# Sums over d in a recommendation tower: float32 matmuls on two row tiles with a masked diagonal made on chip, against rounded pairs and a diagonal laid by transfers; four operands a row against five

## The chip, the core and the metric

The kernel runs on one core of one Trainium2 chip. The metric is the device time of one execution in microseconds (us). Before the change it is 268.33 us, the median of 3 runs (268.19 to 268.42).

## The reference

Each of 512 samples looks up 39 embeddings of 16 floats (D = 16, index d). A cross network then combines them in two layers, sums over d, and three dense layers follow:

```python
e = jnp.stack([tbl_0[ids[:, 0]], ..., tbl_38[ids[:, 38]]], axis=1)      # (512, 39, 16)
h = e; outs = []
for W in (W0, W1):                                  # W0: 128 x 39*39, W1: 128 x 39*128
    Wr = W[:, :, 0].reshape(Hout, 39, Hk)
    h = jnp.einsum('bfd,bqd,hfq->bhd', e, h, Wr)    # (512, 128, 16)
    outs.append(h)
z = jnp.sum(jnp.concatenate(outs, axis=1), axis=2)  # (512, 256)
h = jnp.concatenate([z, dense_ctx], axis=1)         # (512, 272)
h = jnp.maximum(h @ W_top1 + b_top1, 0.0)           # 512 wide
h = jnp.maximum(h @ W_top2 + b_top2, 0.0)           # 256 wide
y = h @ W_top3
```

## The kernel before, in words

The batch runs in 16 blocks of 32 samples; a block has 512 columns, one for each pair of sample and d. Four blocks make a chunk of 128 samples. Blocks are software-pipelined, and every engine has its order written out by hand in a function `step(n, ...)`; semaphores with running counts tie the engines together.

For a block, in the order of the data:

- **Gathers.** GpSimd fetches 32 of the fields by indirect DMA (`gather`, 8 a block). The other 7 are looked up by matmuls with one-hot columns, which VectorE makes (`one_hot_columns`, in steps 0 to 4 alone; `look_up` on TensorE).
- **Stack.** ScalarE and VectorE split each embedding into three bfloat16 parts, and a VectorE transpose (`stack_parts`, tile `stack`) puts the parts of all fields on partitions, with 512 columns.
- **Layer 1.** `place_middle` and `place_outer` are matmuls of `stack` with 0/1 matrices (`select_sb`). They put, on each of 128 rows, one operand in `turn_ps` and four in `outer_ps`: five a row ("bowties": two triples that share an operand). `multiply` (VectorE) forms three products for each half h, `take_hi` (ScalarE) and `take_lo` (VectorE) split them into two float32r parts, and `layer_hi`, `layer_lo`, `layer_squares` accumulate 19 matmuls of 512 columns with the weights in `h1_ps`. The product of each half with h = 1 needs a second copy, `keep_outer(h=1)`, from PSUM.
- **Sums over d.** Layer 2 summed over d is, for each sample, a product of the 128 rows of h1 with its 39 embeddings (and a row of ones for layer 1's own sum: SLOTS = 40), contracted over d. `turn` transposes h1 on TensorE into `turn_ps` (4 groups of 128 columns; a group is 8 samples by 16 d on the partitions). `place_rows` makes the embeddings in the same layout, four matmuls of 40 columns. So that one matmul does 8 samples, its moving operand is a block diagonal, `diag`, of 8 x 40 = 320 columns. Before the change ScalarE and VectorE write a high and a low float32r part of the rows (`take_rows_hi`, `take_rows_lo`), and 8 DMAs a block lay them on the diagonal (`place_diagonal` on SyncE's queue, in tiles zeroed once). h1 too is split in two parts, on ScalarE (`take_h1t_hi`) and VectorE (`take_h1t_lo`). `sum_over_d` then runs three matmuls for each of four groups, all four in one PSUM bank, `sums_ps`, so each group waits for ScalarE to copy out the one ahead (`keep_sums`).
- **Layer 2 and the top.** `z2` contracts the sums of a chunk with W1: 39 float32 matmuls of 128 columns, 13 in each of three steps (`some_z2`; 6, 2 and 5 of them at three places of a step). The fourth step of a chunk has the dense layers instead (`top1`, `top2`, `top3`). The last chunk has its own end, `last_step`.

Two lines show how the sums wait and how `between(g)` puts other work of TensorE between them:

```python
if g:
    pe.wait_ge(sums_ready, GROUPS * n + g)
```

## Time and profile before

| | |
|---|---|
| median of 3 runs | 268.33 us (268.19 to 268.42) |
| profiled execution | 268.42 us |
| its span, first to last instruction | 266.6 us |
| TensorE, matmuls | 217.9 us busy, 82% |
| VectorE | 193.7 us busy, 73% |
| ScalarE | 176.5 us busy, 66% |
| TensorE clock granted, mean | 0.91 |

The profiled time is 1.8 us over the span; what lies between is start and end of the program. A matmul's record ends later than the next one starts, as matmuls are pipelined: the spacing of starts is the rate, the record's length is the latency. A float32 matmul stands in the trace as two matmul instructions, a float32r or bfloat16 one as one. The clock is 1.00 at 2.4 GHz and 0.50 at 1.2 GHz.

### The profile page before, as it was taken

How to read it: one execution, taken by the hardware profiler on the slowest of the kernel's cores; microseconds unless marked ns; L12 is line 12 of the kernel's file. 1: busy time of each engine (PE TensorE's matmuls, PEld its weight loads, DVE VectorE, ACT ScalarE, POOL GpSimd, SP SyncE). 2: the span in 40 equal slices, each digit the busy share in tenths (PEclk: the TensorE clock that was granted, in tenths of full speed). 3: DMA queues.
4: the chain of work that ended last, by engine and by line, in shares of the span. 5: the costliest groups of instructions: out<-in, count | busy, mean ns of one | idle time of the engine just before them, and what ended most of it. 6: DMA issues, size and time to landing. Idle time of an engine off the chain costs nothing.

```text
span 266.6 us, 4190 instructions
## 1 busy us (share of the span) xinstructions
PE 217.9 (82%) x1424; PEld 171.5 (64%) x1424; DVE 193.7 (73%) x281; ACT 176.5 (66%) x332; POOL 135.6 (51%) x132
## 2 busy tenths in 40 slices
PE   0545842948949769499999999999999999999996
PEld 0232521636636547278788787878787787889994
DVE  2884966986796869858989978898987789871200
ACT  2933624774736827568898887888888788886303
POOL 3777877777787777874777865776000000000000
PEclk9975975695986968989999999999999999999999
DMA  6641871100111010110101110111100000000000
GB/s 211 190 98 18 281 300 17 21 7 11 34 25 17 9 32 9 18 25 5 33 15 29 22 21 19 19 28 14 28 13 19 9 18 15 10 25 3 2 0 0
DMA packets 14937, 11.14 MB, mean 42 GB/s; under 512 B 8451, under 2 KB 13955, under 8 KB 14788
## 3 DMA queue, kind: packets, MB, share of 16 engines
q1 hardware_dynamic: 10100, 8.36, 10.5%
q0 software_dynamic: 4096, 1.06, 4.4%
q10 hardware_dynamic: 720, 1.46, 1.7%
q8 instruction: 11, 0.18, 0.3%
q14 instruction: 10, 0.08, 0.1%
HBM read 7.88 MB, written 0.01 MB: 30 GB/s over the span
## 4 chain that ended last, share of the span: by engine, by line
PE 61%; DVE 20%; ACT 7%; issue 6%; DMA 5%; SPq 1%; ACTq 0%; DVEq 0%
PE top_ps L868 8%; PE h_ps L818 8%; PE h_ps L819 8%; DVE one_hot L361 6%; PE outer_ps L807 6%; PE h_ps L825 6%; DVE stack L425 5%; PE sums_ps L855 4%; PE h_ps L1000 3%; PE sums_ps L857 3%; PE sums_ps L856 3%; PE top_ps L894 2%; ACT products_hi L541 2%; PE turn_ps L841 2%; DVE products L438 2%
## 5 line engine op out<-in xcount | busy, mean ns | idle before, releaser
L326 POOL DMA_INDIRECT emb<-table,rows_sb x128 | 135.4, 1058 | 49.2 <-issue 37.3
L449 DVE TENSOR_TENSOR products_lo<-products,products_hi 128x1024 fp32r<-128x1024 f32 x64 | 58.8, 956 | 11.1 <-ACT products_hi L541 11.1
L541 ACT ACTIVATE products_hi<-products 128x1024 fp32r<-128x1024 f32 x64 | 52.6, 849 | 7.1 <-DVE products L438 7.1
L541 ACT ACTIVATE sums<-sums_ps 128x320 f32<-128x320 f32 x61 | 45.6, 748 | 14.9 <-PE sums_ps L857 14.9
L438 DVE TENSOR_TENSOR products<-outer_ps,kept 128x1024 f32<-128x1024 f32 x32 | 38.8, 1212 | 17.9 <-ACT kept L541 15.6
L818 PE MATMUL h_ps<-products_hi,w_hi 128*128 128x512 f32 x96 | 43.3, 451 | 0.6 <-ACT products_hi L541 0.6
L819 PE MATMUL h_ps<-products_hi,w_lo 128*128 128x512 f32 x96 | 39.6, 412 | 0.0
L868 PEld LDWEIGHTS top_ps<-sums,w_sb 128*128 128x128 f32 x234 | 29.9, 194 | 4.1 <-issue 2.5
L868 PE MATMUL top_ps<-sums,w_sb 128*128 128x128 f32 x234 | 31.8, 281 | 0.9 <-issue 0.9
L807 PE MATMUL outer_ps<-stack,select_sb 128*128 128x512 bf16 x64 | 24.0, 467 | 8.2 <-DVE dense_hl L528 6.6
L825 PE MATMUL h_ps<-products_lo,w_hi 128*128 128x512 f32 x96 | 28.2, 402 | 0.7 <-DVE products_lo L449 0.7
L855 PE MATMUL sums_ps<-diag,h1t_hi 128*128 128x320 f32 x60 | 24.1, 402 | 3.5 <-ACT sums L541 2.7
L774 PE MATMUL top_ps<-hot_parts,one_hot 128*128 128x48 bf16 x232 | 13.0, 204 | 16.4 <-DVE one_hot L361 15.5
L541 ACT ACTIVATE kept<-outer_ps 128x512 f32<-128x512 f32 x32 | 18.9, 591 | 10.8 <-PE outer_ps L807 6.0
L818 PEld LDWEIGHTS h_ps<-products_hi,w_hi 128*128 128x128 f32 x96 | 19.5, 204 | 6.3 <-issue 1.9
L774 PEld LDWEIGHTS top_ps<-hot_parts,one_hot 128*128 128x128 bf16 x232 | 9.7, 109 | 21.3 <-DVE one_hot L361 12.9
L440 DVE TENSOR_TENSOR products<-kept 128x512 f32<-128x512 f32 x32 | 21.9, 685 | 0.0
L819 PEld LDWEIGHTS h_ps<-products_hi,w_lo 128*128 128x128 f32 x96 | 19.4, 202 | 3.6
L825 PEld LDWEIGHTS h_ps<-products_lo,w_hi 128*128 128x128 f32 x96 | 17.8, 194 | 4.2 <-DVE products_lo L449 1.2
L425 DVE STREAM_TRANSPOSE stack<-parts 128x512 bf16<-128x512 bf16 x16 | 17.8, 1110 | 2.5 <-DMA parts<-hot_sb 2.0
L856 PE MATMUL sums_ps<-diag,h1t_lo 128*128 128x320 f32 x60 | 18.6, 310 | 0.0
L857 PE MATMUL sums_ps<-diag,h1t_hi 128*128 128x320 f32 x60 | 18.6, 310 | 0.0
(116 smaller groups left out, 323.5 us busy)
## 6 DMA issues: line engine op xcount, KB each, us to landing
diag<-emb_rows SPq DMA_DIRECT2D x128, 20.0 KB
w_sb<-w SPq DMA_DIRECT2D x1, 2496.0 KB, 11.2
emb<-table,rows_sb POOLq DMA_INDIRECT x128
wtop_sb<-wtop SPq DMA_DIRECT2D x2, 512.0 KB, 3.8
parts<-hot_sb SPq DMA_DIRECT2D x48, 7.0 KB
hot_all<-rows_dram SPq DMA_DIRECT2D x1, 672.0 KB, 6.4
sums<-hot_table ACTq DMA_DIRECT2D x1, 464.0 KB, 4.3
sums<-w_ab ACTq DMA_DIRECT2D x1, 448.0 KB
```

The source lines that it names most:

```text
L326: nc.gpsimd.indirect_dma_start(emb[k][:, j, :], None, table, bass.IndirectOffsetOnAxis(ap=rows_sb[:, n, j:j + 1], axis=0),).then_inc(gathe ...
L425: nc.vector.transpose(stack[k % 2][:], parts[k % CHUNK_BLOCKS][:].rearrange("p c d -> p d c")) \
L438: nc.vector.tensor_tensor(products[h][:, PIECES[0], :], second, others, ALU.mult) \
L449: nc.vector.tensor_tensor(products_lo[h][:, tiles, :], products[h][:, tiles, :], products_hi[h][:, tiles, :].bitcast(F32), ALU.subtract).t ...
L541: return nc.scalar.activation(out_, in_, ACT.Copy)
L807: last = nc.tensor.matmul(outer_ps[:, a, :], select_sb[:, 1 + a, :], s, start=True, stop=True)
L818: nc.tensor.matmul(h1_ps[:], w0_hi[:, w, :], hi, start=(w == 0), stop=False)
L819: nc.tensor.matmul(h1_ps[:], w0_lo[:, w, :], hi, start=False, stop=False)
L825: last = nc.tensor.matmul(h1_ps[:], w0_hi[:, PER_HALF * h + t, :], products_lo[h][:, t, :], start=False, stop=False)
L855: nc.tensor.matmul(out_, h1t_hi[:, g, :], hi, start=True, stop=False)
L856: nc.tensor.matmul(out_, h1t_lo[:, g, :], hi, start=False, stop=False)
L868: last = nc.tensor.matmul(top_ps[:, 0:CHUNK], w1_sb[:, f, :], sums[:, c % 2, f, :], start=(f == 0), stop=(f == FIELDS - 1))
```

## The change

The sums over d are computed from float32 operands as they are: h1's transpose is copied once (`h1t`), and `diag` is float32. A matmul now takes 64 partitions, 4 samples of 16 d (PER_TILE = 4), so its diagonal has 4 x 40 = 160 columns; the partitions 0 to 63 and 64 to 127 are two row tiles of TensorE's array, and their matmuls write two PSUM banks. `spread_rows` (VectorE) makes the whole diagonal of a block, 128 x 640, in one multiplication of the rows in PSUM, read four times, with a 0/1 mask from a small table, `masks_sb`; the 8 DMAs, the zeroing and both splits go. A row of layer 1 holds four operands a, b, c, d ("quadruples") and all six products of them, where it held five operands and two triples: `place_outer` runs three matmuls a block, not four, the half h = 1 multiplies by an operand that stays in PSUM, and ScalarE's second copy can start once the first product is formed. The columns of a block are ordered by sample and then d (they were by d and then sample), so VectorE's transpose writes with a step of 16 elements where it wrote in sequence. The squares' parts are picked by masks (`scalar_tensor_tensor` on all 128 partitions) where slices of partitions picked them.

```diff
-OPERANDS = 5
-HALVES = (((0, 2), (1, 2), (0, 1)), ((0, 4), (3, 4), (0, 3)))
+OPERANDS = 4
+HALVES = (((0, 2), (1, 2), (0, 1)), ((0, 3), (1, 3), (2, 3)))
...
+        masks_sb = sb("masks_sb", [P, PER_TILE + 2], F32)
+        diag = [sb(f"diag{i}", [P, PER_TILE, GROUPS * SLOTS], F32) for i in range(2)]
...
-        sums_ps = psum("sums_ps", [P, 512], F32)
+        sums_ps = psum("sums_ps", [P, 2, 512], F32)
...
+            sp.dma_start(masks_sb[:], masks).then_inc(select_loaded, DMAS_IN)
...
-            def place_diagonal(n, k):
-                sp.wait_ge(rows_lo_ready, n + 1)
-                for b in range(GROUP):
-                    rows = slice(b, P, GROUP)
-                    sp.dma_start(diag[k % 2][rows, b].bitcast(F32),
-                                 emb_rows[k % 2][rows].bitcast(F32)) \
-                        .then_inc(diag_placed[k % 2], DMAS_IN)
...
-                nc.vector.transpose(stack[k % 2][:],
+                nc.vector.transpose(stack[k % 2][:].rearrange("p b d -> p d b"),
...
-            def take_rows_lo(n, k):
-            def take_h1t_lo(n):
+            def spread_rows(n, k):
+                dve.wait_ge(rows_done, n + 1)
+                if n > 1:
+                    dve.wait_ge(sums_done, SUMS * (n - 1))
+                rows = emb_rows_ps[:, None, :].broadcast_to([P, PER_TILE, GROUPS * SLOTS])
+                mine = masks_sb[:, 0:PER_TILE, None].broadcast_to([P, PER_TILE, GROUPS * SLOTS])
+                nc.vector.tensor_tensor(diag[k % 2][:], rows, mine, ALU.mult).then_inc(diag_ready, 1)
...
-            def take_rows_hi(n, k, half, first):
-            def take_h1t_hi(n):
+            def take_h1t(n):
...
-                for a in range(2 * h, 2 * h + 2):
+                for a in ((0, 1), (2,))[h]:
...
-                for g in range(GROUPS):
-                    if g:
-                        pe.wait_ge(sums_ready, GROUPS * n + g)
-                    nc.tensor.matmul(out_, h1t_hi[:, g, :], hi, start=True, stop=False)
-                    nc.tensor.matmul(out_, h1t_lo[:, g, :], hi, start=False, stop=False)
-                    nc.tensor.matmul(out_, h1t_hi[:, g, :], lo, start=False, stop=True) \
-                        .then_inc(sums_done, 1)
-                    between(g)
+            def sums_of(k, phase, out_):
+                for g in range(2):
+                    for r in range(ROW_TILES):
+                        rows = slice(64 * r, 64 * r + 64)
+                        cols = slice((2 * phase + g) * SLOTS, (2 * phase + g + 1) * SLOTS)
+                        last = nc.tensor.matmul(
+                            out_[r][:, g * PER_TILE * SLOTS:(g + 1) * PER_TILE * SLOTS],
+                            h1t[rows, 2 * phase + g, :], diag[k % 2][rows, :, cols], start=True, stop=True)
+                        if g:
+                            last.then_inc(sums_done, 1)
...
+                for phase in range(2):
+                    if phase:
+                        pe.wait_ge(sums_ready, SUMS * n + 2)
+                    sums_of(k, phase, [sums_ps[:, i, 0:SUM_COLS] for i in range(2)])
+                    between(phase)
```

The order of the engines moves with it. On TensorE, in the second half of a step that has z2 matmuls (a row that stands for float32 matmuls counts each once), there stood before:

```order
L856 MATMUL sums_ps<-diag,h1t_lo 128x320
L857 MATMUL sums_ps<-diag,h1t_hi 128x320
L825 MATMUL h_ps<-products_lo,w_hi 128x512 x3
L868 MATMUL top_ps<-sums,w_sb 128x128 x2
L855 MATMUL sums_ps<-diag,h1t_hi 128x320
L856 MATMUL sums_ps<-diag,h1t_lo 128x320
L857 MATMUL sums_ps<-diag,h1t_hi 128x320
L795 MATMUL turn_ps<-place_sb,stack 128x40 x4
L868 MATMUL top_ps<-sums,w_sb 128x128 x5
L855 MATMUL sums_ps<-diag,h1t_hi 128x320
```

and with the change there stands, from the last matmul of `layer_hi` on to `place_outer` of the next step:

```order
L796 MATMUL h_ps<-products_hi,w_lo 128x512
L802 MATMUL h_ps<-products_lo,w_hi 128x512 x3
L852 MATMUL top_ps<-sums,w_sb 128x128 x2
L827 MATMUL sums_ps<-diag,h1t 128x160 x4
L770 MATMUL turn_ps<-place_sb,stack 128x40 x4
L852 MATMUL top_ps<-sums,w_sb 128x128 x5
L809 MATMUL h_ps<-squares_hl,w_hi 128x512
L784 MATMUL outer_ps<-stack,select_sb 128x512
```

Four groups of three matmuls, apart from each other, became two clusters of four (the other one stands ahead of `layer_hi` of h = 1), and the matmul of `place_outer` for h = 1 stands alone.

On VectorE one step from transpose to transpose was before:

```order
L425 STREAM_TRANSPOSE stack<-parts 128x512
L438 TENSOR_TENSOR products<-outer_ps,kept 128x1024
L440 TENSOR_TENSOR products<-kept 128x512
L470 TENSOR_TENSOR h1t_lo<-turn_ps,h1t_hi 128x512
L449 TENSOR_TENSOR products_lo<-products,products_hi 128x1024
...
L411 TENSOR_TENSOR rest<-emb,parts 128x128
L463 TENSOR_TENSOR emb_rows<-turn_ps,emb_rows 128x160
L416 TENSOR_TENSOR parts<-rest,parts 128x128
```

and is with the change:

```order
L414 STREAM_TRANSPOSE stack<-parts 128x16x32
L429 TENSOR_TENSOR products<-outer_ps,kept 128x1024
L431 TENSOR_TENSOR products<-outer_ps,kept 128x512
L440 TENSOR_TENSOR products_lo<-products,products_hi 128x1024
...
L400 TENSOR_TENSOR rest<-emb,parts 128x128
L458 TENSOR_TENSOR diag<-turn_ps,masks_sb 128x640
L405 TENSOR_TENSOR parts<-rest,parts 128x128
```

The split of h1 is gone, and in the place of the split of the rows (160 elements a partition) stands the spreading of the rows (640).

On ScalarE the middle of a step was before:

```order
L541 ACTIVATE products_hi<-products 128x1024
L541 ACTIVATE sums<-sums_ps 128x40x8
L541 ACTIVATE products_hi<-products 128x512
L541 ACTIVATE parts<-emb 128x128
L631 ACTIVATE top_sb<-top_ps,b_sb 128x128 x2
L541 ACTIVATE sums<-sums_ps 128x40x8
L541 ACTIVATE emb_rows<-turn_ps 128x160
```

and is with the change:

```order
L526 ACTIVATE products_hi<-products 128x1024
L526 ACTIVATE sums<-sums_ps 128x40x2x4
L526 ACTIVATE products_hi<-products 128x512
L526 ACTIVATE parts<-emb 128x128
L614 ACTIVATE top_sb<-top_ps,b_sb 128x128 x2
L526 ACTIVATE sums<-sums_ps 128x40x2x4
```

The third copy of the sums still stands between the two pieces of `take_hi` of the next block; the copy of the rows behind the fourth is gone.

## Rows read from the trace of the kernel before

**Rows 1.** The page: busy time by engine, and the granted clock in 40 slices.

```profile
PE 217.9 (82%) x1424; PEld 171.5 (64%) x1424; DVE 193.7 (73%) x281; ACT 176.5 (66%) x332; POOL 135.6 (51%) x132
...
PEclk9975975695986968989999999999999999999999
```

**Rows 2.** Busy time by stretch: one early block, then four late ones.

```profile
core 0: us, PE busy (x) PEld busy (x) DVE busy (x) ACT busy (x) POOL busy (x), PEclk, DMA share, GB/s
75.79:93.88 18.09, 13.32 (x102) 9.72 (x102) 14.74 (x22) 10.23 (x20) 13.82 (x15) 0.81 0.11 18
174.92:222.84 47.92, 46.66 (x296) 38.55 (x295) 41.13 (x57) 40.49 (x82) 7.97 (x8) 1.00 0.08 18
```

**Rows 3.** Timeline of TensorE, one late block: start us, us, then the instructions.

```profile
187.39 0.61 PE L807 MATMUL outer_ps<-stack,select_sb 128*128 128x512 bf16 x2 [0.18 <-DVE stack L425]
...
191.99 0.31 PE L855 MATMUL sums_ps<-diag,h1t_hi 128*128 128x320 f32 x1
192.14 0.31 PE L856 MATMUL sums_ps<-diag,h1t_lo 128*128 128x320 f32 x1
...
192.42 0.85 PE L825 MATMUL h_ps<-products_lo,w_hi 128*128 128x512 f32 x3
193.12 0.60 PE L868 MATMUL top_ps<-sums,w_sb 128*128 128x128 f32 x4
193.48 0.39 PE L855 MATMUL sums_ps<-diag,h1t_hi 128*128 128x320 f32 x1
193.71 0.31 PE L856 MATMUL sums_ps<-diag,h1t_lo 128*128 128x320 f32 x1
...
198.65 0.60 PE L807 MATMUL outer_ps<-stack,select_sb 128*128 128x512 bf16 x2 [0.28 <-DVE stack L425]
```

**Rows 4.** Timelines of ScalarE and VectorE in the same block.

```profile
194.21 0.77 ACT L541 ACTIVATE sums<-sums_ps 128x320 f32<-128x320 f32 x1
194.76 0.64 ACT L541 ACTIVATE products_hi<-products 128x512 fp32r<-128x512 f32 x1
...
196.55 0.34 ACT L541 ACTIVATE emb_rows<-turn_ps 128x160 fp32r<-128x160 f32 x1
```

```profile
194.26 1.87 DVE L449 TENSOR_TENSOR products_lo<-products,products_hi 128x1024 fp32r<-128x1024 f32 x2 [0.41 <-ACT products_hi L541]
196.04 0.29 DVE L411 TENSOR_TENSOR rest<-emb,parts 128x128 f32<-128x128 f32 x1
196.92 0.33 DVE L463 TENSOR_TENSOR emb_rows<-turn_ps,emb_rows 128x160 fp32r<-128x160 f32 x1 [0.59 <-ACT emb_rows L541]
197.16 0.28 DVE L416 TENSOR_TENSOR parts<-rest,parts 128x128 bf16<-128x128 f32 x1
197.48 1.12 DVE L425 STREAM_TRANSPOSE stack<-parts 128x512 bf16<-128x512 bf16 x1
```

**Rows 5.** Timeline of TensorE in the last step: float32 matmuls, and narrow ones (128*1).

```profile
249.94 1.06 PE L996 MATMUL outer_ps<-sums,wtop_sb 128*128 128x128 f32 x8
250.93 0.60 PE L903 MATMUL top_ps<-top_sb,wtop_sb 128*1 128x128 f32 x4
251.46 8.97 PE L1000 MATMUL h_ps<-sums,w_sb 128*128 128x128 f32 x78
```

**Rows 6.** Groups by line, shapes apart: count, busy us, mean ns.

```profile
L438 DVE TENSOR_TENSOR products<-outer_ps,kept 128x1024 f32<-128x1024 f32 x32 | 38.8, 1212 | 17.9 <-ACT kept L541 15.6 <-issue 2.2
L470 DVE TENSOR_TENSOR h1t_lo<-turn_ps,h1t_hi 128x512 fp32r<-128x512 f32 x16 | 11.0, 686 | 6.6 <-ACT h1t_hi L541 6.6
L976 PE MATMUL outer_ps<-dense_hl,wtop_dense_hl 96*128 96x128 f32 x4 | 0.6, 282 | 0.0
```

**Rows 7.** Timeline of TensorE: an early block at 1.2 GHz, and the last step's dense matmuls.

```profile
81.74 1.03 PE L807 MATMUL outer_ps<-stack,select_sb 128*128 128x512 bf16 x2
82.56 1.06 PE L841 MATMUL turn_ps<-ident_sb,h_sb 128*128 128x128 f32 x4
...
244.41 0.64 PE L976 MATMUL outer_ps<-dense_hl,wtop_dense_hl 96*128 96x128 f32 x4
```

More of the change, by code:

```diff
@@ L123, in dlrm_cin_tower @@
         rest = sb("rest", [P, PER_QUAD, D], F32)
-        stack = [sb(f"stack{i}", [P, D, BLOCK], BF16) for i in range(2)]
+        stack = [sb(f"stack{i}", [P, BLOCK, D], BF16) for i in range(2)]
         kept = [sb(f"kept{i}", [P, 3, COLS], F32) for i in range(2)]
@@ L182, in dlrm_cin_tower @@
         gathered = [sem(f"gathered{i}") for i in range(CHUNK_BLOCKS)]
-        diag_placed = [sem(f"diag_placed{i}") for i in range(2)]
         y_stored = sem("y_stored")
@@ L488, in early_step @@
                 take_lo(n + 1, 0, False)
-                take_rows_lo(n + 1, n + 1)
+                spread_rows(n + 1, n + 1)
             def step(n, k, more=2):
@@ L509, in step @@
                 if more:
-                    take_rows_lo(n + 1, k + 1)
+                    spread_rows(n + 1, k + 1)
                 if more > 1:
@@ L521, in _ @@
             take_lo(0, 0, True)
-            take_rows_lo(0, 0)
+            spread_rows(0, 0)
             for n in range(EARLY):
@@ L557, in keep_outer @@
             def keep_outer(n, k, h, first):
-                act.wait_ge(outer_done, 2 * n + h + 1)
-                if not first:
-                    act.wait_ge(product_ready, 4 * (n - 1))
-                copy(kept[k % 2][:, 1 + h, :], outer_ps[:, 2 * h, :]).then_inc(outer_ready, 1)
+                if h == 0:
+                    act.wait_ge(outer_done, 2 * n + 1)
+                    if not first:
+                        act.wait_ge(product_ready, 4 * (n - 1))
+                else:
+                    act.wait_ge(product_ready, 4 * n + 1)
+                copy(kept[k % 2][:, 1 + h, :], outer_ps[:, h, :]).then_inc(outer_ready, 1)
             def take_hi(n, h, first, pieces=(0, 1)):
@@ L591, in keep_middle @@
                 copy(kept[k % 2][:, 0, :], turn_ps[:]).then_inc(middle_ready, 1)
-            def take_rows_hi(n, k, half, first):
-                act.wait_ge(rows_done, n + 1)
-                if not first:
-                    act.wait_ge(diag_placed[k % 2], DIAG_DMAS * half)
-                copy(emb_rows[k % 2][:, 0].rearrange("p g f -> p (g f)"), emb_rows_ps) \
-                    .then_inc(rows_hi_ready, 1)
             def keep_h1(n, first):
@@ L690, in step @@
                 keep_sums(n - 1, k - 1, sums_c, [3])
-                if more:
-                    take_rows_hi(n + 1, k + 1, half, False)
                 if more > 1:
@@ L793, in place_rows @@
                 for g in range(GROUPS):
[L794 removed]
+                    rows = group(stack[k % 2], g)
                     last = nc.tensor.matmul(turn_ps[:, g * SLOTS:(g + 1) * SLOTS], rows, place_sb[:],
@@ L960, in between @@
                         some_z2(2)
-                sum_over_d(n - 1, k - 1, half, between)
+                sum_over_d(n - 1, k - 1, between)
                 layer_squares(n)
@@ L1094, in place_bowties, with quadruples @@
[L1094 to L1109 removed]
+def quadruples():
+    shifts = range(FIELDS - 3)
+    rows = [[i, (i + 2) % 36, (i + 10) % 36, (i + 17) % 36] for i in shifts]
+    rows += [[i, (i + 3) % 36, (i + 14) % 36, (i + 23) % 36] for i in shifts]
+    for i in shifts:
+        row = [i, (i + 1) % 36, (i + 5) % 36, 36 + i % 3]
+        rows.append(row[::-1] if i < 9 else row)
+    for i in range(6):
+        g = [i + 6 * j for j in range(6)]
+        rows += [[g[0], g[1], g[2], g[3]], [g[1], g[0], g[4], g[5]], [g[2], g[3], g[4], g[5]]]
+    return rows + [[36, 37, 38, 0]]
@@ L1112, in shape_constants, with place_rows_of_squares @@
+def place_rows_of_squares(operands):
+    kinds = {}
+    for f in range(FIELDS):
+        for kind, r in zip(("hi", "weights_lo", "lo"), [r for r, row in enumerate(operands) if row[0] == f]):
+            kinds[r] = (f, kind)
+    assert len(kinds) == 3 * FIELDS
+    return kinds
 def shape_constants(table_rows, operands):
@@ L1123, in use_row @@
             for a in range(OPERANDS):
-                select[row, a, r] = operands[r][a] == f
+                select[row, a, r] = r < len(operands) and operands[r][a] == f
     for i in range(QUADS):
@@ L1176 @@
                 w0_ab[r, t] = w0[:, a, b]
-                if a != b:
-                    w0_ba[r, t] = w0[:, b, a]
+                w0_ba[r, t] = w0[:, b, a]
     assert len(done) == PAIRS
-    for r, f in squares.items():
+    masks = np.zeros((P, PER_TILE + 2), np.float32)
+    for r in range(P):
+        masks[r, r // D % PER_TILE] = 1.0
+    for r, (f, kind) in squares.items():
         w0_ab[r, TILES] = w0[:, f, f]
+        masks[r, PER_TILE] = -1.0 if kind == "lo" else 0.0
+        masks[r, PER_TILE + 1] = -1.0 if kind == "weights_lo" else 0.0
     id_data = np.stack([ids, size, last, first_row], axis=1)
```

209 lines of the change are left out of this document (77 added, 132 removed).

## The prediction

> **What bounds the kernel now.** I read the page first: TensorE is busy for 82% of the span and VectorE for 73% [rows 1]. The mean mixes two stages, so next come the stretches. In an early block (18.09 us) no engine is full, and the clock is 0.81: one-hot columns on VectorE and look-ups on TensorE stand in series. In four late blocks (47.92 us, 12.0 each) TensorE is busy for 46.66 us at clock 1.00, VectorE for 41.13 and ScalarE for 40.49 [rows 2]. The clock's slices show 9 without a break from about 120 us on [rows 1]: the nine blocks behind the last one-hot columns run in the late manner.
>
> Then the timeline of one late block, from the first matmul of `place_outer` at 187.39 to the same one at 198.65: 11.26 us, in which TensorE idles 0.28 us, behind VectorE's transpose [rows 3]. So two things are near-equal: TensorE's own work (about 11.0 us) and a ring that runs over TensorE, ScalarE and VectorE and closes in the transpose. The change must be costed on both.
>
> **Rates of TensorE.** Three 512-column float32r matmuls take 193.12 - 192.42 = 0.70 us, 0.233 each; one of 320 columns 0.15 [rows 3]. Float32 stands as two instructions: 78 of 128 columns take 8.97 us, less 0.28 for the last one's tail, over 77: 0.113 each [rows 5]. A record outlasts its spacing by 0.31 - 0.15 = 0.16 us [rows 3]; that is the way to the end. Where narrow matmuls (128*1) stand between wide ones there is a toll: eight at 0.113 are 0.90, but the next starts after 0.99; four are 0.45, but the next starts after 0.53. So 0.085 us each time the tile shape changes [rows 5]. The same toll stands where float32 hands over to float32r with no change of tile: 193.71 - 193.48 = 0.23 for a matmul of 0.15 [rows 3].
>
> **The sums on TensorE.** Before, 12 x 0.147 = 1.76 us a block. After, 8 float32 matmuls of 160 columns are 16 instructions; at 0.113 for 128 columns, 160 take 0.14. The trace of before has no two row tiles side by side, so a cluster of eight instructions is bounded from both sides:
> - nothing overlaps: 8 x 0.14 = 1.12 us;
> - a pair overlaps fully, and the weight loads too: 4 x 0.14 = 0.56; if the second tile starts behind the first one's first instruction, 5 x 0.14 = 0.70;
> - between them, streams overlap but each weight load takes its turn. A row gives the turn: four float32r matmuls of 128 columns start over 0.64 - 0.28 = 0.36 us, 0.12 apart [rows 6, 7], though their columns alone would need 0.147 x 128 / 320 = 0.06. So a load needs about 0.11. Eight are 0.88; with the last stream half behind its load, 0.92.
>
> I take 0.92, as it is the one limit that a row shows. Two clusters: 1.84 us. Every cluster is entered and left by a change of tile, four tolls; the toll between z2 and the third sum of before goes with them, the other handovers from float32 stay: net three, +0.25 us. One outer matmul less: -0.22. TensorE's work then grows by 0.08 + 0.25 - 0.22 = 0.11 us a late block.
>
> A rule of the Trainium skill stands against the change here (TensorEngine Tiling (Array Packing), Key Properties): changing the tiling mode drains TensorE. The trace agrees that something is paid, at 0.085 and not at a whole tail of 0.16; at 0.16 the four tolls would put some 0.3 us more on each block, 2.7 us on nine, and the sum would be 275.4, still inside the range below.
>
> **The ring.** With the change it runs, from `place_outer` of a block:
> - TensorE: two outer 0.43, nine matmuls of layer 1 at 0.233 (2.10), middle 0.22: 2.75;
> - first cluster with two tolls 1.09: 3.84; nine more of layer 1 and four z2 instructions at 0.11: 6.39;
> - second cluster to its sixth instruction, where the third sum is whole: toll 0.085, 0.71, tail 0.16: 7.35;
> - ScalarE: the third copy, whose next starts 0.55 later, and the second piece of `take_hi`, 0.64, queued behind it [rows 4]: 8.54;
> - VectorE: second piece of `take_lo`, from ScalarE's end at 195.40 to 196.04, 0.64; `take_rest` 0.25; `spread_rows` 0.75; `take_third` 0.32; transpose and start of TensorE, 197.48 to 198.65, 1.17 [rows 3, 4]: 11.67 us.
>
> `spread_rows` is not in the trace: 640 elements lie between the PSUM rows of 512 (0.686) and 1024 (1.212) [rows 6], so 0.82 long and about 0.75 until the next starts. Before, 0.24 of it was paid for `take_rows_lo` and 0.59 for the wait on ScalarE's `emb_rows` [rows 4], and the wait goes. What makes the ring longer is that the third sum sits at the end of a cluster behind all of layer 1 and z2, and ScalarE does not start `take_hi`'s second piece before it. So 11.67 - 11.26 = +0.41 us a block, more than TensorE's +0.11; the ring decides. In nine blocks: +3.7 us.
>
> **Hidden or small.** The split of h1 (0.686) leaves VectorE early in the ring, where `take_lo` then waits for ScalarE instead: nothing. The second copy of `outer_ps` moves ahead of need. Diagonal DMAs go; no wait of a late block ends on one: nothing. Squares on 128 partitions have as many elements a partition: nothing; should the masked form be dearer, the wait on ScalarE (0.41 [rows 4]) covers it. The copies of the sums read as before and write runs of four floats where they wrote singles: 0.55 down to 0.35 each at best, -0.2 us a block; I leave them. The early blocks lose one outer matmul at 1.2 GHz, (82.56 - 81.74) / 2 = 0.41 us [rows 7], and gain the cluster and tolls, at half clock: +0.1 each, five blocks, +0.5. At the start one more DMA is issued ahead of the ids (+0.4), and VectorE spreads rows of 640 where it made 160 (twice +0.5), against the h1 split and ScalarE's copy ahead of the first products (-1.2): +0.2. The end pays 16 instructions for 12 but has two banks more: 0.
>
> **Sum.** 266.6 + 3.7 + 0.5 + 0.2 = 271.0 of span, and 1.8 around it (268.42 - 266.6): 272.8. The profiled run is 0.1 over the median: **272.7 us**.
>
> **Rivals.**
> - *Faster: pairs overlap and loads too.* Cluster 0.56 to 0.70: the ring falls by twice 0.22 or more, less 0.08 as the sixth instruction comes early: at 0.63 it is about 11.15, -0.1 us a block; TensorE's own work falls by 0.5 to 10.5. With copies of the sums at 0.35, 10.95. So nine blocks give -1 to -3, early ones -0.5 to -1: 266.5 (264 to 268). For it: TensorE's load records overlap matmul records everywhere. Against: the 0.12 spacing. It decides once a cluster takes under 0.7. The Trainium skill (TensorE: Matmul & The Clock Gate, Part 3) says that matmuls on different row groups start 4 ns apart; no row here can show it.
> - *Slower still: the tiles do not overlap.* Cluster 1.12: the ring grows by another 0.20 + 0.13 to 12.0, +0.74 a block, 6.7 in nine; in early ones two clusters at half clock cost 0.6, 3.0 more: 279. For it: two instructions to a matmul, in order, the second of which blocks the other tile's first.
> - *The transpose slows.* It wrote in sequence and takes 1.12 us for 512 elements [rows 4]; a step of 32 bytes on writing may add half. It closes the ring: +0.5 in 14 of the blocks, +7: 279.5. Against: it reads with such a step already, so the rate may be set there.
>
> **Chances.** Loads in turn (272.7): 0.36. Full overlap: 0.32. No overlap: 0.20. Slow transpose: 0.12. A measurement of this kernel can tell about 0.2% (0.5 us). The forecast's own case spans 269.5 to 276 (tolls of 0 to 0.16, cheaper copies); its faster tail and a part of the full overlap fall within 0.2% of before. Faster 0.32, same 0.08, slower 0.60. With both signs likely, the range runs from the faster rival's middle to the slower ones': 264.5 to 280.
>
> **What would show it.** In the profile after: starts of the 16 instructions in a cluster (0.14 apart for no overlap, 0.11 for loads in turn, pairs together for full overlap); the matmul before and behind a cluster 0.085 late; a wait of ScalarE's third `sums` copy on TensorE, then of VectorE's `products_lo` on ScalarE, then of TensorE's `outer_ps` on `stack`; transposes at 1.1 us and 11.7 us apart; `diag` at 0.82. The prediction fails if late blocks are not bounded by this ring, or if the early blocks move by more than 0.5 us each, since their clock hangs on when TensorE idles.

## The result, and the profile after

The changed kernel takes **283.71 us** (median of 4 runs, 282.91 to 284.83), beside 268.26 us for the kernel before on the same chip (267.35 to 268.42): a ratio of 1.0586, 95% interval 1.0538 to 1.0635. The forecast was 272.7 us, with a range of 264.5 to 280.0. Slower was right; the size, and with it the range, was not. The profiled execution took 284.83 us, of which 283.0 are the span.

The page after, its busy times, and three of its groups (count | busy us, mean ns | idle before, and what ended it):

```profile
PE 209.7 (74%) x1456; PEld 160.5 (57%) x1472; DVE 209.6 (74%) x265; ACT 155.2 (55%) x314; POOL 133.0 (47%) x132
...
L414 DVE STREAM_TRANSPOSE stack<-parts 128x512 bf16<-128x512 bf16 x16 | 38.1, 2379 | 3.1 <-DMA parts<-hot_sb 2.5
L784 PE MATMUL outer_ps<-stack,select_sb 128*128 128x512 bf16 x34 | 12.9, 468 | 30.4 <-DVE stack L414 23.1
L526 ACT ACTIVATE sums<-sums_ps 128x320 f32<-128x320 f32 x61 | 26.5, 435 | 15.5 <-PE sums_ps L827 14.0
```

Against [rows 1] TensorE is busy for 8 us less, ScalarE for 21 us less, and the kernel is slower all the same; VectorE is busy for 16 us more, though two kinds of its splits are gone. The row of L414 says why: sixteen transposes take 38.1 us, 2.38 each. The same groups on the page before:

```profile
L425 DVE STREAM_TRANSPOSE stack<-parts 128x512 bf16<-128x512 bf16 x16 | 17.8, 1110 | 2.5 <-DMA parts<-hot_sb 2.0
L541 ACT ACTIVATE sums<-sums_ps 128x320 f32<-128x320 f32 x61 | 45.6, 748 | 14.9 <-PE sums_ps L857 14.9
```

So the change doubled one VectorE instruction (1.110 to 2.379 us) and cut one of ScalarE (0.748 to 0.435 us). TensorE now waits 23.1 us for `stack`.

By stretch, with the columns of [rows 2]: an early block, a late one, and four late ones, each from one start of the transpose to another:

```profile
79.81:99.37 19.56, 13.21 (x104) 9.49 (x105) 15.79 (x20) 9.28 (x19) 15.00 (x15) 0.74 0.08 8
187.09:199.57 12.48, 10.74 (x75) 8.58 (x75) 11.21 (x14) 8.72 (x18) 7.47 (x8) 1.00 0.07 8
174.60:225.93 51.33, 44.81 (x302) 35.47 (x306) 45.07 (x53) 36.47 (x78) 15.70 (x15) 1.00 0.04 5
```

Four late blocks took 47.92 us with TensorE busy for 46.66 [rows 2]; now they take 51.33 with TensorE busy for 44.81. TensorE is no longer nearly full: a ring decides. (A ring is a chain of waits over several engines that comes back to where it began, so that one turn of it sets the time of a block.) Its members in the late block, first on TensorE (start us, us, then the instruction, and in brackets the idle time before it and its releaser):

```profile
189.53 0.60 PE L784 MATMUL outer_ps<-stack,select_sb 128*128 128x512 bf16 x2 [1.67 <-DVE stack L414]
...
192.07 0.39 PE L762 MATMUL turn_ps<-stack,select_sb 128*128 128x512 bf16 x1
192.39 0.81 PE L827 MATMUL sums_ps<-diag,h1t 64*128 64x160 f32 x8
193.14 0.51 PE L795 MATMUL h_ps<-products_hi,w_hi 128*128 128x512 f32 x1
193.48 0.39 PE L796 MATMUL h_ps<-products_hi,w_lo 128*128 128x512 f32 x1
...
195.34 0.61 PE L852 MATMUL top_ps<-sums,w_sb 128*128 128x128 f32 x4
195.88 0.81 PE L827 MATMUL sums_ps<-diag,h1t 64*128 64x160 f32 x8
```

then on ScalarE:

```profile
196.72 0.44 ACT L526 ACTIVATE sums<-sums_ps 128x320 f32<-128x320 f32 x1 [1.01 <-PE sums_ps L827]
197.05 0.62 ACT L526 ACTIVATE products_hi<-products 128x512 fp32r<-128x512 f32 x1
```

and on VectorE, where it closes:

```profile
187.09 2.38 DVE L414 STREAM_TRANSPOSE stack<-parts 128x512 bf16<-128x512 bf16 x1
...
197.71 0.69 DVE L440 TENSOR_TENSOR products_lo<-products,products_hi 128x512 fp32r<-128x512 f32 x1 [0.69 <-ACT products_hi L526]
...
198.52 0.82 DVE L458 TENSOR_TENSOR diag<-turn_ps,masks_sb 128x640 f32<-128x640 f32 x1
...
199.57 2.38 DVE L414 STREAM_TRANSPOSE stack<-parts 128x512 bf16<-128x512 bf16 x1
```

The three waits in brackets are those that the forecast named: ScalarE's third copy on TensorE, `products_lo` on ScalarE, `outer_ps` on `stack`. The ring is the forecast one. From start to start its sections add up like this (a toll is the extra time that TensorE takes where the tile shape changes):

| section of the ring | forecast us | measured us | difference |
|---|---|---|---|
| transpose and start of TensorE (187.09 to 189.53) | 1.17 | 2.44 | +1.27 |
| outer, nine of layer 1, middle, toll (to 192.39) | 2.84 | 2.86 | +0.02 |
| first cluster (to 193.14) | 1.00 | 0.75 | -0.25 |
| nine of layer 1, four z2, toll (to 195.88) | 2.64 | 2.74 | +0.10 |
| second cluster until the third sum is taken (to 196.72) | 0.87 | 0.84 | -0.03 |
| third copy, second piece of `take_hi` (to 197.71) | 1.19 | 0.99 | -0.20 |
| VectorE up to the next transpose (to 199.57) | 1.96 | 1.86 | -0.10 |
| sum | 11.67 | 12.48 | +0.81 |

One row is off by more than a quarter of a microsecond, and it is the transpose. What the edit does to it is in the diff: `stack` was `[P, D, BLOCK]` and is `[P, BLOCK, D]`, with the transpose writing through `rearrange("p b d -> p d b")`. It goes through the 512 elements in the same order as before, but two elements in a row now land 16 bf16 = 32 bytes apart.

### The profile page after: what moved, and what is told of

Its sections match the earlier page's. It is cut to its first block, busy times and chain, and to the rows that moved or that the text cites. A ratio compares the mean times of both kernels' runs of the same rounds, so it can differ in the third digit from the quotient of the medians.

```text
span 283.0 us, 4111 instructions
## 1 busy us (share of the span) xinstructions
PE 209.7 (74%) x1456; PEld 160.5 (57%) x1472; DVE 209.6 (74%) x265; ACT 155.2 (55%) x314; POOL 133.0 (47%) x132
## 4 chain that ended last, share of the span: by engine, by line
PE 52%; DVE 20%; issue 6%; ACT 4%; another core or an unknown queue 1%; DVEq 0%; ACTq 0%
DVE stack L414 12%; PE h_ps L795 9%; PE sums_ps L827 8%; PE h_ps L796 8%; PE h_ps L802 7%; PE top_ps L852 4%; PE outer_ps L784 3%; PE h_ps L980 3%; DVE one_hot L348 3%; ACT products_hi L526 2%; PE top_ps L878 2%; PE turn_ps L818 2%; DVE diag L458 2%; DVE parts L405 1%; DVE rest L400 1%
## 5 line engine op out<-in xcount | busy, mean ns | idle before, releaser
L313 POOL DMA_INDIRECT emb<-table,rows_sb x128 | 132.8, 1038 | 63.4 <-issue 37.0
L440 DVE TENSOR_TENSOR products_lo<-products,products_hi 128x1024 fp32r<-128x1024 f32 x64 | 59.7, 958 | 20.7 <-ACT products_hi L526 20.7
L429 DVE TENSOR_TENSOR products<-outer_ps,kept 128x1024 f32<-128x1024 f32 x32 | 40.7, 1273 | 15.3 <-ACT kept L526 9.7
L795 PE MATMUL h_ps<-products_hi,w_hi 128*128 128x512 f32 x96 | 45.0, 469 | 1.0 <-ACT products_hi L526 1.0
L414 DVE STREAM_TRANSPOSE stack<-parts 128x512 bf16<-128x512 bf16 x16 | 38.1, 2379 | 3.1 <-DMA parts<-hot_sb 2.5
L784 PE MATMUL outer_ps<-stack,select_sb 128*128 128x512 bf16 x34 | 12.9, 468 | 30.4 <-DVE stack L414 23.1
L526 ACT ACTIVATE sums<-sums_ps 128x320 f32<-128x320 f32 x61 | 26.5, 435 | 15.5 <-PE sums_ps L827 14.0
L827 PE MATMUL sums_ps<-diag,h1t 64*128 64x160 f32 x248 | 25.2, 322 | 0.0
L795 PEld LDWEIGHTS h_ps<-products_hi,w_hi 128*128 128x128 f32 x96 | 19.6, 205 | 9.7 <-issue 5.3
L827 PEld LDWEIGHTS sums_ps<-diag,h1t 64*128 64x128 f32 x248 | 17.8, 186 | 7.1 <-issue 5.9
L348 DVE TENSOR_TENSOR one_hot<-hot_all,hot_rows_of_tile 128x1024 bf16<-128x1024 int16 (+1 forms) x28 | 18.8, 731 | 0.1
L784 PEld LDWEIGHTS outer_ps<-stack,select_sb 128*128 128x128 bf16 x48 | 4.2, 107 | 25.8 <-DVE stack L414 15.6
```

The lines of the kernel that those rows point to most:

```text
L313: nc.gpsimd.indirect_dma_start(emb[k][:, j, :], None, table, bass.IndirectOffsetOnAxis(ap=rows_sb[:, n, j:j + 1], axis=0),).then_inc(gathe ...
L348: nc.vector.tensor_tensor(one_hot[t % RING][:, 0:tiles, :], samples.broadcast_to([P, tiles, CHUNK]), hot_rows_of_tile[:, 0:tiles, :], ALU. ...
L414: nc.vector.transpose(stack[k % 2][:].rearrange("p b d -> p d b"), parts[k % CHUNK_BLOCKS][:].rearrange("p c d -> p d c")) \
L429: nc.vector.tensor_tensor(products[h][:, PIECES[0], :], second.broadcast_to([P, 2, COLS]), others[:, 0:2, :], ALU.mult).then_inc(product_r ...
L440: nc.vector.tensor_tensor(products_lo[h][:, tiles, :], products[h][:, tiles, :], products_hi[h][:, tiles, :].bitcast(F32), ALU.subtract).t ...
L526: return nc.scalar.activation(out_, in_, ACT.Copy)
```

## The experiments

**Theory:** the write step of the transpose is the whole loss, and the rest of the change costs or brings a few microseconds. **Rivals:** the float32 sums, the spreading of the rows and the dearer squares cost it; or the operation slows by its read and write steps together.

### The changed kernel with a transpose that writes runs of four

```
-        stack = [sb(f"stack{i}", [P, BLOCK, D], BF16) for i in range(2)]
+        stack = [sb(f"stack{i}", [P, BLOCK // PER_TILE, D, PER_TILE], BF16) for i in range(2)]
...
-                nc.vector.transpose(stack[k % 2][:].rearrange("p b d -> p d b"),
+                nc.vector.transpose(stack[k % 2][:].rearrange("p t d j -> p d t j"),
...
-        masks[r, r // D % PER_TILE] = 1.0
+        masks[r, r % PER_TILE] = 1.0
```

> The changed kernel with one edit: a block's columns are ordered by tile of four samples, d, sample in the tile, so the transpose writes runs of four bfloat16 (8 bytes) where it wrote single elements 32 bytes apart; the masks follow. Theory A (the step on writing is what doubled the transpose to 2.38 us, and the transpose closes the ring): the transpose falls to 1.1 to 1.5 us, late z2 blocks from 12.48 to about 11.2 to 11.6 us, the time from 283.7 to 265 to 271. Rival B (the write pattern is not the cause, or the ring has another member as long): transpose or block length stay, time over 279.

Measured: **265.97 us** (264.83 to 267.3), ratio to the kernel before 0.9896 (0.9839 to 0.9952); before was 269.11 in these runs. The columns of a tile of four samples now run (d, sample) instead of (sample, d), so four written elements are neighbours; the same number of instructions on every engine. Its group of transposes, and one block from transpose to transpose:

```profile
L414 DVE STREAM_TRANSPOSE stack<-parts 128x512 bf16<-128x512 bf16 x16 | 17.8, 1111 | 2.6 <-DMA parts<-hot_sb 2.0
```

```profile
184.37 1.11 DVE L414 STREAM_TRANSPOSE stack<-parts 128x512 bf16<-128x512 bf16 x1
...
195.57 1.11 DVE L414 STREAM_TRANSPOSE stack<-parts 128x512 bf16<-128x512 bf16 x1
```

The transpose is back at 1.11 us and the block falls from 12.48 to 11.20 us, by 1.28: the transpose's 1.27 one for one, as a member of a ring should give. That holds for three of every four late blocks: between starts of the transpose they take 12.50, 12.48, 13.89 and 12.49 us in the changed kernel and 11.23, 11.21, 12.62 and 12.22 here, so the fourth gives only 0.27; what bounds that one was not followed. The kernel falls by 17.7 us, 1.1 a block on average. ScalarE still waits 0.95 us for the third sum.

### The kernel before with the slow transpose alone

```
-        stack = [sb(f"stack{i}", [P, D, BLOCK], BF16) for i in range(2)]
+        stack = [sb(f"stack{i}", [P, BLOCK, D], BF16) for i in range(2)]
...
-                nc.vector.transpose(stack[k % 2][:],
+                nc.vector.transpose(stack[k % 2][:].rearrange("p b d -> p d b"),
...
-                    rows = slice(b, P, GROUP)
+                    rows = slice(b * D, (b + 1) * D)
```

> The kernel before with one part of the change alone: columns ordered by sample and then d, so that the transpose writes with a step of 32 bytes; groups of eight samples in sequence, the diagonal's DMAs and the copies of the sums follow. Sums, splits, transfers and five operands stay. Theory A: transpose 2.4 us in place of 1.1, in the ring of 16 blocks, so +1.3 us a block less what cheaper copies of the sums (0.75 to about 0.45 us each) give back: 280 to 288. Rival B (the two clusters of sums or the masked diagonal are what costs): within 2 us of before, 268.

Measured: **283.0 us** (282.12 to 284.15), ratio 1.0514 (1.0458 to 1.057). Five operands, the splits, the diagonal transfers and the twelve float32r sums all stay; only the order of the columns is that of the change. Its transposes and its copies of the sums:

```profile
L425 DVE STREAM_TRANSPOSE stack<-parts 128x512 bf16<-128x512 bf16 x16 | 38.1, 2382 | 3.0 <-DMA parts<-hot_sb 2.5
L541 ACT ACTIVATE sums<-sums_ps 128x320 f32<-128x320 f32 x61 | 26.7, 437 | 22.3 <-PE sums_ps L857 21.8
```

This one edit gives the time of the whole change within 1 us (283.0 and 283.7). It also shows the second effect of the order of the columns: a copy of the sums, which in the kernel before writes single floats 16 bytes apart, now writes runs and takes 0.44 instead of 0.75 us.

### The two effects of the column order taken apart, in the kernel before

```
-        stack = [sb(f"stack{i}", [P, D, BLOCK], BF16) for i in range(2)]
+        stack = [sb(f"stack{i}", [P, BLOCK // 4, D, 4], BF16) for i in range(2)]
...
-                    rows = slice(b, P, GROUP)
+                    rows = slice(b // 4 * 64 + b % 4, (b // 4 + 1) * 64, 4)
...
-            at = (k % CHUNK_BLOCKS) * BLOCK + g
-            return (sums[:, c % 2, :, at:at + BLOCK - GROUPS + 1:GROUPS],
+            at = (k % CHUNK_BLOCKS) * BLOCK + g * GROUP
+            return (sums[:, c % 2, :, at:at + GROUP],
```

> The kernel before with one edit: the columns of stack and of h1 run in tiles of four samples (tile, d, sample), so that a group of 128 columns is contiguous, the transpose writes runs of four bf16 and the sums are copied in runs of eight samples. Five operands, splits, diagonal transfers and twelve float32r sums stay. It is the partner of the run with four operands and runs of four (266.0 us): what lies between the two is the rest of the change (float32 sums on two row tiles, masked diagonal, four operands) at an equal transpose. Theory (copies of the sums lie beside the ring of before): transposes 1.11 us, sums copies 0.44 instead of 0.75 us, time 267 to 269 us, so that the rest of the change is worth 1 to 3 us. Rival (ScalarE's copies are on the ring of before, 0.3 us each once or twice a block): 262 to 265 us, and then the rest of the change costs time.

Measured: **262.35 us** (261.44 to 262.58), ratio 0.9739 (0.9706 to 0.9773), before 269.27. The expected 267 to 269 missed: I had the copies of the sums beside the ring, and the time is the one that the rival with these copies on the ring gave. Groups, and four late blocks by the columns of [rows 2]:

```profile
L541 ACT ACTIVATE sums<-sums_ps 128x320 f32<-128x320 f32 x61 | 26.7, 437 | 20.9 <-PE sums_ps L857 20.6
...
L425 DVE STREAM_TRANSPOSE stack<-parts 128x512 bf16<-128x512 bf16 x16 | 17.9, 1116 | 2.4 <-DMA parts<-hot_sb 1.9
```

```profile
158.96:205.40 46.44, 45.58 (x291) 37.97 (x294) 41.07 (x57) 37.15 (x82) 16.03 (x16) 1.00 0.09 20
170.91:181.91 11.00, 10.93 (x71) 9.20 (x72) 10.23 (x14) 8.84 (x20) 7.76 (x8) 1.00 0.14 25
```

A block of 11.26 us became one of 11.00 in which TensorE is busy for 10.93: now it is TensorE that bounds it, at the 11.0 us that the prediction had worked out as its own work.

With this run the three effects have prices. Before to this one: -6.9 us (269.27 to 262.35). The copies of the sums are the likely main part, which is not shown: 61 of them fall by 18.9 us in all, and in a late block `take_hi` starts 0.33 us behind the third where it was 0.55. The matmuls of L841 and L795, which take their columns one beside the other now, fall too, from 17.3 to 15.8 us in all; no run here parts the two. This one to the kernel before with the slow transpose: +20.7 us (262.35 to 283.0), 1.29 a block on average, for the write step of the transpose. And the rest of the change (float32 sums, masked diagonal, four operands): +0.7 where the transpose is slow (283.0 to 283.7), +3.6 where it is fast (262.35 to 265.97). The kernels of such a difference ran on up to three occasions, with the kernel before at 268.26, 269.11 and 269.27; so about 1 us of each is open.

### Operations by themselves

This run leaves the computation out. It repeats single instructions on 128 partitions, four times each, with the write and read steps set one at a time:

```
 strided = parts[:].rearrange("p c d -> p d c")
 transpose(w_flat[:].rearrange("p (d b) -> p d b", d=D), strided)
 transpose(w_runs4[:].rearrange("p (t d j) -> p d t j", d=D, j=4), strided)
 transpose(w_step16[:].rearrange("p (b d) -> p d b", d=D), strided)
 transpose(w_step16[:].rearrange("p (b d) -> p d b", d=D), flat[:])
```

> Leaves the whole computation out: zeros are pushed through single instructions, four of each form, each waiting for the one ahead. Transposes of 128 x 512 bfloat16: read with a step of 32 bytes and written in sequence (expected 1.1 us), runs of eight, runs of four, step of 32 bytes (2.4), and the same with reads in sequence, and a step of 4 bytes on writing. Theory A: the write step alone decides, runs of 4 and 8 are near 1.1. Rival: it is read and write steps together, so that a read in sequence with a stepped write is near 1.1. Copies of 320 from PSUM on VectorE and ScalarE: if the write's step made them dear, runs of four or eight cost 0.43 us at any read order; if the jump on reading did, those that read in sequence do. TensorE clusters of float32 matmuls of 160 columns: alternate row tiles 0.14 us a pair if they overlap wholly, same tile 0.14 us an instruction, full 128 rows 0.14 an instruction.

The transposes on VectorE (four each; written in sequence, in runs of eight and of four, at a step of 32 bytes; then the read in sequence):

```profile
11.11 4.52 DVE L94 STREAM_TRANSPOSE w_seq<-parts 128x512 bf16<-128x512 bf16 x4 [0.78 <-PE ps L131]
...
15.66 4.52 DVE L96 STREAM_TRANSPOSE w_eight<-parts 128x512 bf16<-128x512 bf16 x4
...
20.22 4.53 DVE L98 STREAM_TRANSPOSE w_four<-parts 128x512 bf16<-128x512 bf16 x4
...
24.78 9.61 DVE L100 STREAM_TRANSPOSE w_sixteenth<-parts 128x512 bf16<-128x512 bf16 x4
...
34.42 2.95 DVE L102 STREAM_TRANSPOSE w_seq<-flat 128x512 bf16<-128x512 bf16 x4
...
37.41 9.46 DVE L104 STREAM_TRANSPOSE w_sixteenth<-flat 128x512 bf16<-128x512 bf16 x4
...
46.90 3.12 DVE L106 STREAM_TRANSPOSE w_second<-flat 128x512 bf16<-128x512 bf16 x4
```

Divided by four: 1.13 us for sequence, runs of eight and runs of four alike; 2.40 at a write step of 32 bytes; 2.37 at that write step even where the read is in sequence. So the read step that was there before costs 0.39 us (1.13 against 0.74), and none of it once the write step is there (2.40 against 2.37): the slower side decides, they do not add. A write step of 4 bytes costs 0.04 us (0.78 against 0.74). That ends the rival of the two steps together.

The Trainium skill (SBUF — State Buffer, Specifications (TRN2)) says that SBUF has lines of 16 bytes and wants at least two hits on a line for full bandwidth. These runs agree as far as they go: four bf16 to a line run at or near the full rate, whether next to each other (1.13 us, as in sequence, both behind the stepped read) or, at the step of 4 bytes, alternate ones (0.78 against 0.74); one to a line takes more than twice as long. No run puts exactly two on a line.

The copies of 320 float32 from PSUM on ScalarE (four each; `step` writes singles 16 bytes apart, `jump` reads out of sequence):

```profile
63.92 1.84 ACT L115 ACTIVATE act_seq_runs<-ps 128x320 f32<-128x320 f32 x4
65.79 3.01 ACT L115 ACTIVATE act_seq_step<-ps 128x320 f32<-128x320 f32 x4
68.83 1.84 ACT L115 ACTIVATE act_jump_runs<-ps 128x320 f32<-128x320 f32 x4
70.71 3.01 ACT L115 ACTIVATE act_jump_step<-ps 128x320 f32<-128x320 f32 x4
```

0.46 us with runs and 0.75 with a step, whatever the read does. The slow copies of the kernel before come from their writes alone.

And the cluster of sums, between wide bf16 matmuls: four matmuls on alternate row tiles, four on one tile, four on all 128 rows:

```profile
18.65 0.81 PE L128 MATMUL bank<-diag,h 64*128 64x160 f32 x8
19.39 1.47 PE L124 MATMUL warm<-x 128*128 128x512 bf16 x6
20.79 0.81 PE L128 MATMUL bank<-diag,h 64*128 64x160 f32 x8
...
35.84 1.35 PE L128 MATMUL bank<-diag,h 64*128 64x160 f32 x8
37.12 1.47 PE L124 MATMUL warm<-x 128*128 128x512 bf16 x6
...
46.47 1.25 PE L150 MATMUL bank<-diag,h 128*128 128x160 f32 x8
47.56 1.46 PE L124 MATMUL warm<-x 128*128 128x512 bf16 x6
48.85 1.25 PE L150 MATMUL bank<-diag,h 128*128 128x160 f32 x8
```

On two row tiles the next wide matmul starts 0.74 us after the first of the cluster, on one tile 1.28, on all 128 rows 1.09. The pair overlaps in full.

The same rows price the change of tile. On all 128 rows the eight instructions take 1.09 us, 0.136 each, and the six wide ones behind them 1.29. Beside the 64-row tiles the six wide ones take 1.40, and the cluster 0.74 where its four pairs need 4 x 0.136 = 0.54. So going into the 64-row tiles and back costs 0.11 + 0.20 = 0.31 us, 0.15 for each of the two changes.

### One move on ScalarE, with and without the slow transpose

Both versions put the second piece of `take_hi` ahead of the copy of the third sum, which is the link through which the third sum enters the ring:

```
-                keep_sums(n - 1, k - 1, sums_c, [2])
                 if more:
                     take_hi(n + 1, 0, False, [1])
+                keep_sums(n - 1, k - 1, sums_c, [2])
```

The changed kernel with this move alone:

> The changed kernel with one move alone: on ScalarE the second piece of take_hi stands ahead of the copy of the third sum, not behind it; the columns are as the change has them, so the transpose keeps its 2.38 us. Theory (a late block is set by the ring that I forecast, which passes through the third sum, and the transpose lengthens it): taking the third sum out of the ring shortens it by ScalarE's copy of 0.33 to 0.44 us and by part of its wait of 1.0 us for the sum, so 0.4 to 1.0 us a late block and less in the early ones: 275 to 279 us. Rival (with the slow transpose VectorE is the bound by its own work, and the third sum is beside the point): nothing, 283 us. The version with runs of four gained 6.4 us from the same move; if this one gains clearly more, the ring is tighter here because TensorE has slack.

Measured: **277.04 us** (275.49 to 277.79), ratio 1.028 (1.0239 to 1.032): 6.7 us less than the changed kernel. The third sum was in the ring, as forecast, and VectorE's own work (44.98 of 49.57 us in its four late blocks) was not the bound. Not every block gains: the four late ones take 11.71, 12.21, 13.88 and 11.74 us, beside 12.50, 12.48, 13.89 and 12.49 without the move.

```profile
169.75:219.32 49.57, 44.81 (x302) 35.48 (x306) 44.98 (x52) 36.80 (x77) 15.75 (x15) 1.00 0.04 5
```

The changed kernel with runs of four and this move:

> The edit of runs of four and, on ScalarE, the second piece of take_hi for the next block ahead of the third copy of the sums. Ring theory (the third sum holds up take_hi's second piece, and by it take_lo, the diagonal and the transpose): with the transpose at 1.1 us, ScalarE's copy and piece leave the ring, late blocks fall by another 0.5 to 1.0 us to about 10.5, time 258 to 264. Rival (TensorE's own 10.4 us and VectorE's 10.2 us of work bind by then): no more than 1 us below the kernel with runs of four alone.

Measured: **259.59 us** (259.13 to 260.08), ratio 0.9647 (0.9606 to 0.9688), the fastest of all and 3.5% below the kernel before. Two late blocks of it, and two waits in the second:

```profile
168.60:179.24 10.64, 10.57 (x75) 8.63 (x75) 10.07 (x14) 8.85 (x18) 8.51 (x8) 1.00 0.09 9
179.24:190.52 11.28, 11.15 (x80) 9.10 (x79) 10.16 (x14) 9.09 (x19) 1.18 (x2) 1.00 0.03 4
...
189.36 0.28 ACT L526 ACTIVATE z_sb<-top_ps 128x128 f32<-128x128 f32 x1 [0.78 <-PE top_ps L852]
...
190.19 0.29 DVE L405 TENSOR_TENSOR parts<-rest,parts 128x128 bf16<-128x128 f32 x1 [0.56 <-ACT parts L526]
```

In the block of 75 matmul records TensorE is busy for 10.57 of 10.64 us, so its own work is now the bound, 0.36 us below the 10.93 of the kernel before with runs. The next block is another kind: at its end TensorE begins the dense layers where it had z2 matmuls. There ScalarE waits 0.78 us for the last z2 matmul (`z_sb`), ScalarE's part of the split of the embeddings (`parts`) queues behind that copy, and VectorE waits 0.56 us for it ahead of the transpose. So the move gives nothing in a block of this kind (11.28 us, and 11.20 without the move), although TensorE's records fill 11.15 us of it.

The partner, the kernel before with runs of four and the same move:

> The kernel before with tiles of four samples and, on ScalarE, the second piece of take_hi ahead of the copy of the third sum. It is the partner of the fastest version with four operands (259.6 us). Theory: in the kernel before the third sum is whole long before ScalarE comes to it, so that the move only takes a copy of 0.33 to 0.44 us from ahead of take_hi; TensorE's own work of 11.0 us a late block is then the bound: 0 to 3 us below the run without the move. Rival: the gain is that of the version with four operands, 6 us, and the rest of the change is worth nothing in the end.

Measured: **263.46 us** (260.51 to 264.04), ratio 0.9764 (0.9716 to 0.9811). Beside 262.35 without the move the two intervals overlap: nothing gained, where 0 to 3 us were expected; TensorE was the bound already. So at the same columns and the same order on ScalarE the rest of the change is worth -3.9 us (263.46 to 259.59), while without the move it costs 3.6.

### Where in the program it went

Starts of the transpose of the first, the eighth and the fifteenth block cut each span in four (us):

| kernel | start | seven early blocks | seven late blocks | to the end |
|---|---|---|---|---|
| before | 21.7 | 105.3 | 83.5 | 56.1 |
| changed | 22.6 | 113.2 | 90.2 | 57.1 |
| before, slow transpose | 22.4 | 114.0 | 88.9 | 56.8 |
| changed, runs of four | 22.1 | 103.8 | 82.3 | 55.6 |
| before, runs of four | 21.2 | 103.3 | 81.0 | 55.2 |
| before, runs and move | 22.0 | 103.5 | 80.9 | 55.2 |
| changed, move | 22.3 | 109.6 | 87.4 | 56.3 |
| changed, runs and move | 22.7 | 100.1 | 80.4 | 55.0 |

The loss of the change is 0.9 + 7.9 + 6.7 + 1.0 us. The gain of the fastest version over its partner, 3.6 us of span, lies in the early blocks (3.4).

## Why the prediction was wrong

**The ring: right.** Late blocks turned from near-equal bounds to the ring that the prediction wrote down, with the three waits in the order it gave.

**The direction: right by luck.** The forecast had the kernel slower by 4.4 us, 3.7 of it because the third sum lengthens the ring. With the transpose at its old 1.11 us the changed kernel is not slower but 1.0% faster than before (265.97 us, ratio 0.9896, interval 0.9839 to 0.9952). What made it slower is the one term that the forecast left as it was. The miss of 11.0 us is the sum of two of opposite sign: the slow transpose, +17.7 us (265.97 to 283.71), and the rest of the change, 6.7 us below the forecast of 272.7.

**The failing step: "The transpose slows".** The sum kept 1.12 us for the transpose, put its slowing aside as a rival of 0.12, and priced it at +0.5 us. It measured +1.27. With 2.44 in the place of 1.17 and all else as forecast, the ring would be 12.94, above the measured 12.48; with runs of four, where the transpose stays at 1.11, the ring is 11.20, below the forecast 11.67 by the other rows of the table. The argument against ("it reads with such a step already, so the rate may be set there") had the two sides wrong: a read step costs 0.39 us of 512 elements, a write step 1.6 (2.37 against 0.74).

The trace of before had a row for it, and it was read for something else. In [rows 4] ScalarE's copy of 320 elements takes 0.77 us, longer than its 512 in 0.64 behind it; the shorter one writes floats 16 bytes apart. That row says that writing one element to a place costs about 1 ns more per element ((0.77 - 0.44) / 320, with the 0.44 that the copy has after). Applied to 512 elements it gives 0.53 us, the rival's own price. So the row supports the mechanism and should have raised its chance far above 0.12; it would still not have given the full size. VectorE's transpose pays 2.5 ns per element (1.27 / 512), its plain copies 0.75 ((3.03 - 2.07) / 4 / 320, from the rows of the copies on VectorE below). Why the transpose pays three times as much is open.

```profile
50.05 2.07 DVE L107 COPY dve_seq_runs<-ps 128x320 f32<-128x320 f32 x4
...
52.15 3.03 DVE L107 COPY dve_seq_step<-ps 128x320 f32<-128x320 f32 x4
```

**The copies of the sums: right in size, left out of the sum.** They were put at -0.2 us a block "at best" and left. In the ring of the change the third copy's next starts 0.33 us after it (0.55 before), which is the -0.20 of the table. In the kernel before, contiguous columns are worth 6.9 us, 0.4 a block, and how much of that is these copies no run parts; the prediction had the ring of before at 11.26 and TensorE at 11.0, and did not ask which member of the ring could shrink.

**The cluster: the full overlap held, not the loads in turn.** I chose 0.92 us since "a load needs about 0.11", from four float32r matmuls 0.12 apart [rows 6, 7]. The last step of the changed kernel, where the two tiles have buffers of different names, shows the pairs:

```profile
263.71 0.30 PE L827 MATMUL h_ps<-diag,h1t 64*128 64x160 f32 x1
263.72 0.30 PE L827 MATMUL turn_ps<-diag,h1t 64*128 64x160 f32 x1
263.85 0.30 PE L827 MATMUL h_ps<-diag,h1t 64*128 64x160 f32 x1
```

Pairs start 0.01 us apart and follow each other after 0.14, with two weight loads to a pair. So two loads in turn take at most 0.07 each, or they run side by side; their records in the late block start 0.01 us apart and last 0.19 each, which speaks for the second. The four matmuls of [rows 7] that gave 0.12 all use one tile, so they could not show it. The rival "pairs overlap and loads too" was the true one on this point, and its consequence (266.5 us) is what the version with runs of four shows: 265.97 us, though the faster copies and tolls dearer than it counted have a part in it.

The Trainium skill (TensorE: Matmul & The Clock Gate, Part 3) has matmuls on different row groups start 4 ns apart; here the pairs start 6 to 7 ns apart in the trace, so it agrees that they run side by side.

**The tolls: undersized.** The prediction charged 0.085 us for each change of tile, 0.17 for a cluster. In the late block 0.09 lies ahead of the first cluster (192.07 to 192.39 for a matmul of 0.23), 0.20 inside it (0.75 for 4 x 0.136), and 0.11 behind the first wide matmul (0.34 for 0.23): 0.40 in all. Of these 0.31 is the change of tile, as in the run of single operations; what is left fits the handover from float32 to float32r, which the prediction knew. The price of 0.16 a toll, at which the prediction also worked out the time, was the nearer one. The prediction's own row hid half of the toll: behind the narrow matmuls of [rows 5] the wide ones start at 251.46 and 251.67, 0.21 apart where the next ones are 0.11 apart, and that second part lies inside the record of 78. The first cluster with its tolls then takes 0.54 + 0.40 = 0.94 us, where 0.92 + 0.17 = 1.09 was charged: a stream too dear by 0.38 and tolls too cheap by 0.23.

**`spread_rows`, the squares, the hidden parts: right.** `diag` takes 0.82 us as forecast. The masked squares take 0.745 us (0.696 before) and no wait follows from them. No wait ends on the lost transfers.

**The early blocks: wrong, by the prediction's own sign.** It said that it fails if they move by more than 0.5 us each; the seven moved by 7.9 us, 1.1 each. Apart from the transpose they came near what was forecast, +0.5 us, and +0.2 for the ends. At equal columns (both with runs of four) they differ by 0.5 and 1.3 (0.9 of the latter at the start, where two kernels with the same start, the kernel before with runs of four and the one with the move as well, differ by 0.8); so the 7.9 us are the transpose again. Between two kernels that differ in its write step alone the seven early blocks lose 9.4 us (103.8 to 113.2) and 10.7 us (103.3 to 114.0), for 7 x 1.27 = 8.9 us of longer transposes. The early stretch pays the full price although VectorE is busy for only 89.9 of its 113.2 us; the granted clock there is 0.77 beside 0.78 in the first pair, so it explains little. Why it is somewhat more than the full price is open.

## What to carry to other kernels

Where a change turns the layout of a buffer, cost its writer before anything else: look at the step between two elements in the order in which the instruction writes them, and find a row of the same trace in which some instruction already writes at such a step. The remedy is cheap: the layout needs only short runs (four elements here), not a full sequence, and a mask or an index table absorbs the new order. And a change is not worth one number: the same edits cost 3.6 us or gave 3.9 us by where ScalarE's queue had one copy, since they trade TensorE's work for a place in a ring.

## What the runs showed of the hardware

- VectorE's transpose of 128x512 bf16: 0.74 us read and written in sequence, 1.13 with a read step of 32 bytes, 2.37 to 2.40 with a write step of 32 bytes, 1.13 with runs of four bf16, 0.78 with a write step of 4 bytes.
- Copies of 320 float32 out of PSUM: on ScalarE 0.46 us written in runs, 0.75 at a step of 16 bytes; on VectorE 0.52 and 0.76; the order of reading PSUM made no difference.
- Float32 matmuls of 160 columns on two row tiles of 64: pairs start 0.01 us apart, 0.14 from pair to pair, loads included; on one tile 0.14 from instruction to instruction (1.28 for eight, 0.20 of it toll).
- Going from 128-row to 64-row tiles and back costs TensorE 0.31 us at a granted clock of 1.00, 0.15 a change.
